# Two blocks looked up by TensorE, and new batches of sums, in a feature-interaction kernel

## The diff under test

Four of the 1000-row tables are moved to the front of the order of fields (`SMALL`, `ORDER`) and so make up blocks 0 and 1; the host pads each to 1024 rows. For the first part these two blocks are not gathered. Their 4 x 256 ids are broadcast to all partitions, VectorE compares them with the row numbers of eight tiles of 128 table rows, and TensorE multiplies the table rows by the resulting one-hot columns, accumulating over the eight tiles; block 0 lands in `turned`, block 1 in `zsum`. Both lie in the ring `y` until the first products. The batches of sums are chosen by a search that weighs the sums of the fullest column tile, a constant per batch and the distance from four visits, with at most 5 visits. GpSimd's additions begin at block 10 and not 11.

```diff
+HOT, HOT_TILES = 4, 8
+SMALL = [f for f in range(FIELDS) if TABLE_ROWS[f] <= HOT_TILES * P][:HOT]
+ORDER = SMALL + [f for f in range(FIELDS) if f not in SMALL]
...
-ADDED_FROM = 11
-LAG_ADDED, BATCHED_ADDED = 6, 4
+ADDED_FROM = 10
+LAG_ADDED = 6
 BATCHED = [4, 4, 4]
+MOST, CHANGE, UNEVEN = 5, 0.3, 0.06
...
+    def longest(batch):
+        sums = [0] * 4
+        for s in sum((visits[v] for v in batch), []):
+            for f in range(2):
+                halves_added = PARTS[part][1] == HALF and MATE[s] == 1 and STEPS[s][1] >= ADDED_FROM
+                sums[z_row(2 * s + f)[1] // 32] += 0 if halves_added else 1
+        return max(sums) * PARTS[part][1] / HALF
...
-        late = part == NPARTS - 1 and STEPS[visits[units[0][0]][0]][1] >= ADDED_FROM - 1
-        shares = max(1, round(sum(map(len, units)) / (BATCHED_ADDED if late else BATCHED[part])))
-        for i in range(shares):
-            batches.append(sum(units[len(units) * i // shares:len(units) * (i + 1) // shares], []))
+        best = [(0, [])]
+        for end in range(1, len(units) + 1):
+            found = []
+            for start in range(end):
+                batch = sum(units[start:end], [])
+                if len(batch) <= MOST or start == end - 1:
+                    cost = longest(batch) + CHANGE + UNEVEN * (len(batch) - BATCHED[part]) ** 2
+                    found.append((best[start][0] + cost, best[start][1] + [batch]))
+            best.append(min(found))
+        batches += best[-1][1]
...
-    if PARTS[b // BLOCKS][1] < HALF and b % 2 and b >= 12:
+    if PARTS[b // BLOCKS][1] < HALF and b % 2 and (b >= 12 or b < HOT // 2):
         TURNS[-1].append(b)
...
+        hot_idx = sb("hot_idx", [P, HOT * 256], I32)
+        onehot = y[:, 0:HOT_TILES, :, :].rearrange("p t f c -> p t (f c)")
+        hot_rows = y[:, HOT_TILES:HOT_TILES + 2, :, :].rearrange("p s f c -> p (s f c)").rearrange(
+            "p (t f d) -> p t f d", t=HOT_TILES, f=HOT)
...
             sp.dma_start(idx[:, :, :], ids.rearrange("(t p) f -> p t f", p=P)).then_inc(idx_in, 16)
+            sp.dma_start(hot_idx[:, :], hot_ids.partition_broadcast(P)).then_inc(hot_ids_in, 16)
             sp.dma_start(cst[:, :], consts).then_inc(const_in, 16)
+            for i in range(2):
+                tiles = slice(HOT_TILES // 2 * i, HOT_TILES // 2 * (i + 1))
+                sp.dma_start(hot_rows[:, tiles, :, :], hot_tables[:, tiles, :, :]).then_inc(hot_in[i], 16)
...
-            for b in range(NPARTS * BLOCKS):
+            for b in range(HOT // 2, NPARTS * BLOCKS):
...
+            def look_up(blocks):
+                for t in range(HOT_TILES):
+                    if t % (HOT_TILES // 2) == 0:
+                        pe.wait_ge(hot_in[t // (HOT_TILES // 2)], 16)
+                    pe.wait_ge(onehot_ready, t + 1)
+                    for b in blocks:
+                        for f in range(2):
+                            cols = slice(256 * (2 * b + f), 256 * (2 * b + f + 1))
+                            last = pe.matmul((turned, zsum)[b][EMBED * f:EMBED * (f + 1), 0:256],
+                                             hot_rows[:, t, 2 * b + f, :], onehot[:, t, cols], start=(t == 0),
+                                             stop=(t == HOT_TILES - 1), tile_position=(0, EMBED * f))
+                last.then_inc(block_turned, len(blocks))
...
             def turn(blocks):
-                if blocks[0]:
-                    pe.wait_ge(emb_ready, blocks[0])
+                if blocks[0] < HOT // 2:
+                    look_up(blocks)
+                    return
+                pe.wait_ge(emb_ready, blocks[0])
...
+                bank, at = (zsum, 0) if b == 1 else (turned, at)
...
         def _(dve):
+            dve.wait_ge(hot_ids_in, 16)
+            dve.wait_ge(const_in, 16)
+            for t in range(HOT_TILES):
+                dve.tensor_scalar(onehot[:, t, :], hot_idx[:, :], hot_row[:, t:t + 1], None, ALU.is_equal
+                                  ).then_inc(onehot_ready, 1)
```

More of the change, by code:

```diff
@@ L101, in group_of, with z_row @@
     return first
+def z_row(q):
+    at, extra = PLACES[q]
+    return at // GROUP, 32 * (at % 4) + 4 * ((at % GROUP) // 4) + extra
 def visits_of(width):
@@ L181, in place @@
     return h, slice(col, col + width), range(start // P, (start + width) // P)
-def z_row(q):
-    at, extra = PLACES[q]
-    return at // GROUP, 32 * (at % 4) + 4 * ((at % GROUP) // 4) + extra
 def sums_of(j):
@@ L228, in last_batch, with build @@
     return max(j for j, batch in enumerate(BATCHES) if VISITS[batch[0]][0] == part and group_of(VISITS[batch[0]][1][0]) == g)
-def build(nc, dense_t, ids, tables, w1, b1, w2, b2, w3, kstream, kstream4, consts, out):
+def build(nc, dense_t, ids, hot_ids, hot_tables, tables, w1, b1, w2, b2, w3, kstream, kstream4, consts, out):
     F32, I32 = mybir.dt.float32, mybir.dt.int32
@@ L240, in sem @@
             return ctx.enter_context(nc.semaphore(name))
-        cst = sb("cst", [P, P + SEL + 32 + SELQ + 32])
+        cst = sb("cst", [P, P + SEL + 32 + SELQ + 32 + HOT_TILES])
         ident = cst[:, 0:P]
         sel = cst[:, P:P + SEL + 32]
-        selq = cst[:, P + SEL + 32:]
+        selq = cst[:, P + SEL + 32:P + SEL + 32 + SELQ + 32]
+        hot_row = cst[:, P + SEL + 32 + SELQ + 32:]
         idx = sb("idx", [P, HALVES * TPH, FIELDS], I32)
@@ L272, in build @@
         const_in = sem("const_in")
+        hot_ids_in = sem("hot_ids_in")
+        hot_in = [sem(f"hot_in{i}") for i in range(2)]
+        onehot_ready = sem("onehot_ready")
         small_in = sem("small_in")
@@ L292, in gathers_into @@
         def gathers_into(b):
-            return 32 * sum(len(place(i // BLOCKS)[2]) for i in range(b % RAW_RING, b + 1, RAW_RING))
+            return 32 * sum(len(place(i // BLOCKS)[2]) for i in range(b % RAW_RING, b + 1, RAW_RING)
+                            if i >= HOT // 2)
         def kept(h, n):
@@ L526, in save_block @@
                 act.copy(diag[EMBED * (q % 2):EMBED * (q % 2) + EMBED, d % DIAG_RING, q // 2, 0:width],
-                         turned[rows, at:at + width]).then_inc(diag_saved, 1)
+                         bank[rows, at:at + width]).then_inc(diag_saved, 1)
                 if h and n >= NORMAL:
@@ L534, in save_block @@
                     act.wait_ge(four_in[(n - NORMAL) // 2], 16 * 8)
-                act.copy(emb_of[:, kept(h, n), cols], turned[:, at:at + width]).then_inc(emb_ready, 1)
+                act.copy(emb_of[:, kept(h, n), cols], bank[:, at:at + width]).then_inc(emb_ready, 1)
                 if h and n % 2 and n < BLOCKS - 1:
@@ L606, with weights @@
     K = a["L0_rec_kernel"]
-    def weights(out_field, moved):
+    def weights(*fields):
+        out_field, moved = (ORDER[f] for f in fields)
         if out_field < moved:
@@ L633 @@
         for r in range(2):
-            weight = W1[pair_index(*sorted(pairs[r]))]
+            weight = W1[pair_index(*sorted(ORDER[f] for f in pairs[r]))]
             if g < FULL:
@@ L642 @@
     w3[:, :, 0] = a["W_top3"].reshape(-1, P).T
-    consts = np.zeros((P, P + SEL + 32 + SELQ + 32), np.float32)
+    consts = np.zeros((P, P + SEL + 32 + SELQ + 32 + HOT_TILES), np.float32)
     consts[:, 0:P] = np.eye(P, dtype=np.float32)
@@ L648 @@
         consts[32 * r:32 * r + 32, P + SEL + 32 + SELQ + r] = 1.0
+    consts[:, P + SEL + 32 + SELQ + 32:] = np.arange(P * HOT_TILES).reshape(P, HOT_TILES)
+    hot_tables = np.zeros((HOT, P * HOT_TILES, EMBED), K.dtype)
+    for i, f in enumerate(SMALL):
+        hot_tables[i, 0:TABLE_ROWS[f]] = a[f"tbl_{f}"]
     def chunks(w, n):
@@ L654 @@
         "dense_t": np.ascontiguousarray(a["dense_ctx"].T.reshape(DENSE, HALVES, HALF)),
-        "ids": a["ids"],
+        "ids": np.ascontiguousarray(a["ids"][:, ORDER]),
+        "hot_ids": np.ascontiguousarray(a["ids"][0:256, SMALL].T).reshape(-1),
+        "hot_tables": np.ascontiguousarray(hot_tables.reshape(HOT, P, HOT_TILES, EMBED).transpose(1, 2, 0, 3)),
         "w1": w1,
@@ L670 @@
     out = nc.dram_tensor("out", (BATCH, 1), mybir.dt.float32, kind="ExternalOutput").ap()
-    build(nc, h["dense_t"], h["ids"], [h[f"tbl_{f}"] for f in range(FIELDS)], h["w1"], h["b1"], h["w2"],
+    build(nc, h["dense_t"], h["ids"], h["hot_ids"], h["hot_tables"], [h[f"tbl_{f}"] for f in ORDER], h["w1"], h["b1"], h["w2"],
           h["b2"], h["w3"], h["kstream"], h["kstream4"], h["consts"], out.rearrange("b o -> o b"))
```

## The computation

```python
e = stack([tbl_f[ids[:, f]] for f in range(40)], axis=1)     # 1024 x 40 x 64, f32
p, q = e[:, row], e[:, col]                                  # 780 pairs of fields, row < col
z = einsum('bpk,epk,bpe->bp', p, kernel, q)                  # kernel: 64 x 780 x 64
h = concatenate([z, dense_ctx], axis=1)                      # 780 + 16
h = maximum(h @ W_top1 + b_top1, 0.0)                        # 512
h = maximum(h @ W_top2 + b_top2, 0.0)                        # 256
y = h @ W_top3                                               # 1
```

## Baseline

| what | value |
|---|---|
| median of 3 runs | 654.98 us (653.6 to 655.11) |
| profiled execution | 655.31 us, span 653.5 us |
| TensorE busy | 618.8 us, 95%; granted clock 0.996 |
| VectorE busy | 452.8 us, 69% |
| GpSimd busy | 454.1 us, 69% (320 gathers, 65 additions) |
| TensorE busy, 0 to 40 us | 14.0 us |
| TensorE, VectorE, GpSimd busy, 100 to 300 us | 197.9, 154.8, 150.3 us |
| TensorE, VectorE, GpSimd busy, 480 to 560 us | 80.0, 76.0, 74.0 us |
| DMA, 0 to 10 us | 84% of its engines, 244 GB/s |
| chain that ended last | TensorE 86%, GpSimd 8%, issue 3%, VectorE 2% |

### Its profile

The page is one execution under the profiler, slowest core; times in us unless marked ns, Lnnn a source line. Parts: engine busy times, 40 slices in busy tenths (PEclk is TensorE's granted clock), DMA queues, the critical chain, the costliest instruction groups (busy, mean ns, idle before and its releaser), DMA issues.

```text
span 653.5 us, 11775 instructions
## 1 busy us (share of the span) xinstructions
PE 618.8 (95%) x4816; PEld 321.4 (49%) x4816; DVE 452.8 (69%) x405; ACT 70.6 (11%) x156; POOL 454.1 (69%) x389
## 2 busy tenths in 40 slices
PE   0579999999999999999999999999999999999997
PEld 0346767677666766677733333333333333324443
DVE  0246876788767876887777688889999999990000
ACT  1111011001021011001211110010010100001111
POOL 5777777777767777777777775269998999990000
PEclk9989999999999999999999999999999999999999
DMA  6124444444434444444543433213222222400000
GB/s 167 44 70 107 128 109 108 109 128 119 117 106 108 115 110 120 109 125 106 146 120 100 98 91 92 73 41 94 61 72 61 56 77 61 146 4 6 3 0 0
DMA packets 32899, 57.33 MB, mean 88 GB/s; under 512 B 9864, under 2 KB 10000, under 8 KB 32720
## 3 DMA queue, kind: packets, MB, share of 16 engines
q1 hardware_dynamic: 19152, 41.37, 21.0%
q0 software_dynamic: 10240, 10.51, 8.7%
q10 hardware_dynamic: 3456, 4.72, 2.6%
HBM read 51.58 MB, written 0.00 MB: 79 GB/s over the span
## 4 chain that ended last, share of the span: by engine, by line
PE 86%; POOL 8%; issue 3%; DVE 2%; DMA 1%; POOLq 0%; ACT 0%; DVEq 0%
PE prod L401 48%; PE zsum L425 24%; PE prod L445 5%; POOL raw L357 4%; POOL y L364 4%; PE turned L379 3%; DVE y L596 2%; PE prod L464 2%; PE prod L408 1%; PE turned L445 1%; PE zsum L445 1%; PE turned L464 1%; DMA raw<-tbl,idx 0%; DMA idx<-ids 0%; POOLq L235 0%
## 5 line engine op out<-in xcount | busy, mean ns | idle before, releaser
L596 DVE TENSOR_TENSOR y<-prod,emb 128x1024 f32<-128x1024 f32 (+1 forms) x390 | 440.8, 1190 | 127.6 <-PE prod L401 127.4
L357 POOL DMA_INDIRECT raw<-tbl,idx x320 | 302.1, 944 | 101.7 <-issue 95.7
L401 PE MATMUL prod<-emb,kw 64*128 64x256 f32 (+1 forms) x2280 | 363.0, 462 | 0.1
L401 PEld LDWEIGHTS prod<-emb,kw 64*128 64x128 f32 x2280 | 211.7, 188 | 134.3 <-issue 71.2
L425 PE MATMUL zsum<-y,cst 128*32 128x256 f32 (+1 forms) x2080 | 173.4, 438 | 3.4 <-DVE y L596 2.7
L364 POOL TENSOR_TENSOR y<-y 128x1024 f32<-128x1024 f32 x65 | 151.8, 2368 | 31.1 <-DVE y L596 31.0
L425 PEld LDWEIGHTS zsum<-y,cst 128*32 128x32 f32 x2080 | 64.0, 109 | 99.7 <-DVE y L596 41.5
L526 ACT COPY diag<-turned 64x256 f32<-64x256 f32 (+1 forms) x60 | 26.3, 438 | 331.9 <-PE turned L379 325.8
L379 PE MATMUL turned<-cst,raw 128*128 128x128 f32 x160 | 28.8, 297 | 26.8 <-DMA raw<-tbl,idx 26.0
L379 PEld LDWEIGHTS turned<-cst,raw 128*128 128x128 f32 x160 | 17.2, 145 | 51.6 <-issue 50.4
L445 PE MATMUL prod<-z,raw 128*128 128x512 f32 x72 | 31.4, 595 | 0.0
(11 more groups left out here) (20 smaller groups left out, 21.6 us busy)
## 6 DMA issues: line engine op xcount, KB each, us to landing
kw<-kstream SPq DMA_DIRECT2D x117, 320.0 KB
raw<-tbl,idx POOLq DMA_INDIRECT x320
emb<-emb ACTq DMA_DIRECT2D x72, 64.0 KB, 2.1
raw<-w SPq DMA_DIRECT2D x1, 1600.0 KB, 6.8
w_sb<-w SPq DMA_DIRECT2D x1, 512.0 KB, 6.0
z_rest<-z SPq DMA_DIRECT2D x32, 8.0 KB
z_rest<-dense_t SPq DMA_DIRECT2D x4, 64.0 KB, 5.7
idx<-ids SPq DMA_DIRECT2D x1, 160.0 KB, 2.7
```

The lines of the kernel that those rows point to most:

```text
L357: pool.indirect_dma_start(raw[:, slot, i, EMBED * f:EMBED * (f + 1)], None, tables[field], bass.IndirectOffsetOnAxis(ap=idx[:, t, field:fi ...
L401: last = pe.matmul(acc[:, f, to], w[rows, :], emb_of[rows, kept(h, n), cols], start=True, stop=True, tile_position=(EMBED * f, 0))
L596: dve.tensor_tensor(y[:, v % Y_RING, :, used].rearrange("p f (k c) -> p f k c", k=two), prod[v % PRODS][:, :, used].rearrange("p f (k c) - ...
```

## On the chip

Run time went down by 2.3%.

| what | before | after |
|---|---|---|
| median | 654.31 us (4 runs) | 639.38 us (639.16 to 639.51, 4 runs) |
| ratio | | 0.9771, 95% interval 0.9755 to 0.9786: faster |
| profiled execution, span | 655.31, 653.5 us | 639.3, 637.5 us |
| TensorE busy, 0 to 40 us | 14.0 us | 27.6 us |
| sums on TensorE, busy | 173.4 us | 166.0 us |

A forecast was written before the change was run, and what follows sets the result against it. GpSimd's gathers were taken to bound the first 25.7 us, then TensorE, over 98% busy. From 655 us it took 9 for the start, 10 for the first parts' sums and 5 for the last part: 631 us, range 622 to 642.

The forecast's parts named there:

- The start: First blocks: eight gathers fewer bring later blocks 10 us forward, first product near 19 us rather than 25.7; 9 us won.
- The loads, "not that chain": Start of the kernel: 1.5 MB of extra loads delay the early transfers, but not the chain up to the first product.
- The sums of the first two parts: Sums before 340 us: they take 104.2 us against 91 if balanced; most of those 13 us can go, 10 counted.
- The last part: Better-filled rounds and ten sums fewer, against four added visits and VectorE 95% busy from 480 to 560 us: 5 us won.
- The way to a slower kernel: TensorE waits at a hundred batch changes, 0.3 us each, and loads cancel the start's gain: 660 us; slower given 0.03.

## Looking back

### Why the prediction was nearly right in its time, and wrong in its split

The main cause of the measured gain of 14.9 us is that eight gathers are no longer issued ahead of the others. With the look-up as the only change the kernel took 644.33 us against 655.21, 10.9 us less; with all of the change but the eight gathers issued again it took 649.3 us against 639.38 with them left out, 9.9 us more. The forecast was 631 us, 622 to 642, and 639.38 lies in that range. Its split was wrong: of 24 us it gave 9 to the start and 15 to the sums; of the 16.0 us between the two profiled spans 10.5 came at the start (11.5 by 69 us, less two rounds of sums and a batch) and 5.5 from the sums. So the sums were 9.5 us short of their forecast, and by luck 1.5 us more at the start hid part of that.

**The start, forecast at 9 us: a little more.** The reasoning was that each gather takes 1.25 us on GpSimd, that blocks reach TensorE in that order, and that the look-up fits into the time TensorE waits. The look-up was slower than forecast: TensorE could begin only when the table rows had landed, at 9.3 us, ran the first tiles at half clock, and the first product started at 21.4 us, where 19 was forecast. VectorE's comparisons, at 0.68 us each, were quicker than the 1.2 allowed. This cost next to nothing behind it: the turn of the seventh block still waited 0.5 us for its gathers, at 31.4 us where 30.6 was forecast, and with seven of the eight look-up tiles left out the kernel took 639.77 us. The room is small: in the slowest execution with the look-up as the only change (646.43 us, the others 643.86 to 644.36) the look-up ended 1.4 us later and lay on the path.

The extra gain over 9 us is the clock. The turn of the seventh block came 9.4 us earlier, and by the end of the work next behind it, at 44.7 us in the kernel before, 10.6 us were won. Between the two lies a stretch of half clock in the kernel before: 3.41 us from 40.8 us, right behind a wait of 2.4 us for gathers, when TensorE's work was on the path. The half clock on its first products (twenty instructions in 4.63 us, 2.43 after) cost nothing that was seen: two later turns waited 1.3 and 2.4 us for gathers anyway. The profiled execution after shows full clock from 13.0 us until its work ends. The Trainium skill, page "TensorE: Matmul & The Clock Gate", section "HAM oscillation — how this bites in real kernels", tells of waits for data behind which the clock is halved, and prices the throttled time at half its length. By that the stretch from 40.8 us is worth an estimated 1.7 us. The trace agrees: the turn, the products and the sums in it took 1.5 us more than the same rows do at full clock, and with spare transposes in TensorE's waits, which kept the clock full there, that work took 1.6 us less and the whole kernel 1.0 us less.

**The loads, "not that chain": only just.** The prediction held that 1.5 MB of extra transfers delay nothing that matters. With most of the look-up left out the turn of block 3 stood 4.2 us waiting for gathers that landed 6.8 us behind their issue, where 2.3 to 3.2 us is usual later. In the changed kernel the look-up itself ends late enough to hide that. A faster look-up would have met it.

**The sums of the first two parts, forecast at 10 us: 3.7. This is the term that was mis-sized most.** "Most of those 13 us can go": the 13 us were the busy time of the sums, 104.2 us, less that of perfectly balanced rounds, 91 us (a round is the time in which each of the four column tiles does one sum), and nearly all of it was taken for imbalance that a search could remove. The batch lists, which the functions of the kernel give without running it, say otherwise. Of 26 batches in each part of 256 columns, 18 already had four sums in each column tile. The fullest tiles add up to 106 rounds a part, against 97.5 at best: 17 rounds over both parts, 7.9 us, were imbalance. The new search brings them to 102 a part. Eight rounds of 0.465 us are 3.7 us. It is held there by its cap of five visits: without cap and costs the same search finds 98, in longer batches, which no kernel here ran. The other 5 us or so of the 13 were never imbalance: a first batch of the last part lies in the same window (1.9 us), and each of the 52 batches counts some 0.07 us more as busy than it takes in the chain (1.93 us in the timeline, 1.86 in the chain), 3.6 us. The trace of the changed kernel gives 98.4 us for the same 1560 instructions, against 102.3 before, if that batch of the last part is taken off 104.2.

**The last part, forecast at 5 us: 1.8.** Rounds go from 71 to 67, 3.7 us, half of it from balance and half from the ten sums that block 10's additions spare. The forecast looked for a limit in VectorE. Instead, 39 of 49 batches already had equal column tiles, so that in blocks 14 to 19 the lead grew by only 0.15 us, and the limit that showed was GpSimd's order of work: its last gather ends at 393.5 us, its first addition starts then, and TensorE waited 2.1 us. With the additions begun one block later the kernel took 638.73 us, no slower than the changed one. Whether VectorE would have held back a better balance was not tried.

**The way to a slower kernel**, a hundred changes of batch that cost 0.3 us each, did not show. There are 99 batches, where there were 101, and TensorE's waits for VectorE ahead of sums are 2.1 us in all, where they were 2.7.

The parts nearly add: 10.9 for the look-up and 6.4 for batches and additions alone are 17.3 us. The fair sum to set beside them is 16.5, which the changed kernel with the additions from block 11 won on the same chip against the same runs of the kernel before; the 14.9 above go by four other runs of it (653.6 to 655.11 us). About 0.5 us of the 6.4 may be the half clock of 40.8 us, which did not fall on that work, and the look-up won the same stretch, which can be won once. The rest of the difference is left open.

### What to carry to other kernels

Before busy time over an ideal is priced as imbalance, count the rounds from the lists that the program builds: less than a third of the excess here was imbalance that the change could remove. Where an engine starts late because another one issues its inputs at a fixed pace, leaving out items at the head of that queue is worth the pace times their number for everything behind, and a slow substitute on an idle engine is free as long as it ends before the inputs behind it land. Moving work to an engine is worth nothing at the place where that engine is still busy with the previous task, and one short wait for it can turn a third of the chain of waits over to its line.

### What the runs showed of the hardware

- The pace of GpSimd's gathers (0.94 us busy and 0.30 between two, 1.25 in all) slipped to 1.32 to 1.43 us just while VectorE did its eight comparisons (7.8 to 13.2 us), and came back behind them. With one comparison and all the loads the pace stayed at 1.25 us, with the DMA engines 80% busy in the first 10 us against 79%. So it went with the comparisons and not with the loads; why is not shown. The slip costs some 0.5 us of the 10. Landings did grow with the loads, to 6.8 us.
- Eight comparisons of 128x1024 int32 with one number per partition took 5.40 us, 0.68 each, where six products of that size with one operand in PSUM took 6.88, 1.15 each. The Trainium skill, page "VectorE: DVE Perf Modes", section "The perf-mode tier table (the rule you actually need)", gives tensor_scalar on f32 in SBUF a mode of 2x and tensor_tensor 1x. The rows fit that, with int32 coming in and f32 going out.
- A batch of 24 sum instructions and one of 32 take the same 1.86 us, and 36 instructions with a fullest tile of six sums take 2.79 us in the chain: time goes by the fullest column tile. The Trainium skill, page "TensorEngine Tiling (Array Packing)", section "Theoretical Speedup", allows up to four times for tiles of 32 columns. By these rows it is reached when all four are filled: sixteen sums take the time of the fullest tile's four.
- From product 24, at 69 us, to the last at 588 us the lead of the kernel with the look-up alone stayed between 8.85 and 8.88 us: a start that is won is carried to the end unchanged where TensorE is busy throughout.
